# The output projection of two attention layers as three passes over rounded operands instead of one in plain float32

**Profile.** The page is one execution under the profiler, slowest core; times in us unless marked ns, Lnnn a source line. Parts: engine busy times, 40 slices in busy tenths (PEclk is TensorE's granted clock), DMA queues, the critical chain, the costliest instruction groups (busy, mean ns, idle before and its releaser), DMA issues.

```text
span 2088.0 us, 25271 instructions
## 1 busy us (share of the span) xinstructions
PE 1828.1 (88%) x6814; PEld 894.4 (43%) x6815; DVE 1249.5 (60%) x2693; ACT 786.3 (38%) x1486; POOL 626.9 (30%) x588
## 2 busy tenths in 40 slices
PE   5699999999986589999997689999999986699997
PEld 3344444444432334444444344444444434444443
DVE  5666676757442989999996435544545334634333
ACT  3154345434533854545544033233333432211110
POOL 2044325433432046666665211011101002511111
PEclk9799999999988589999999799999999997599999
DMA  5100110000002990000001000000000006432220
GB/s 162 44 31 7 37 36 31 7 16 10 17 1 68 341 376 4 0 0 0 0 0 46 0 1 0 1 0 1 1 0 0 1 1 251 158 89 72 83 82 28
DMA packets 57213, 104.53 MB, mean 50 GB/s; under 512 B 14382, under 2 KB 18478, under 8 KB 55216
## 3 DMA queue, kind: packets, MB, share of 16 engines
q1 hardware_dynamic: 51456, 86.75, 12.6%
q0 software_dynamic: 5680, 16.85, 2.1%
HBM read 51.60 MB, written 53.82 MB: 50 GB/s over the span
## 4 chain that ended last, share of the span: by engine, by line
PE 65%; DVE 11%; issue 11%; POOL 6%; ACT 5%; DMA 0%; DVEq 0%; ACTq 0%; POOLq 0%; SPq 0%
PE bank L520 10%; PE bank L631 10%; PE bank L1527 7%; PE bank L1543 4%; PE bank L1102 3%; PE bank L608 3%; PE bank L600 3%; DVE mtmp L838 3%; PE bank L567 2%; PE bank L604 2%; PE bank L1120 2%; PE bank L1086 2%; PE bank L537 2%; PE bank L573 1%; PE bank L569 1%
## 5 line engine op out<-in xcount | busy, mean ns | idle before, releaser
L520 PE MATMUL bank<-xnT,wq 128*128 128x512 f32 x512 | 251.6, 627 | 4.3 <-DVE mtmp L838 1.5
L339 POOL TENSOR_TENSOR probs<-probs,mk_a 128x512 f32<-128x512 f32 x128 | 162.9, 1299 | 250.6 <-ACT probs L717 250.5
L631 PE MATMUL bank<-wo,attnT 128*128 128x512 f32 x512 | 228.2, 600 | 0.0
L631 PEld LDWEIGHTS bank<-wo,attnT 128*128 128x128 f32 x512 | 98.8, 195 | 112.1 <-issue 107.8
L520 PEld LDWEIGHTS bank<-xnT,wq 128*128 128x128 f32 x512 | 93.1, 196 | 124.5 <-issue 113.1
L1527 PE MATMUL bank<-w_in,mxT 128*128 x312 | 142.6, 600 | 2.1 <-DVE mxT L1593 2.1
L600 PE MATMUL bank<-probs,va 128*32 128x512 f32 x512 | 125.9, 609 | 11.5 <-ACT probs L726 9.8
L719 ACT ACTIVATE probs<-bank 128x512 f32<-128x512 f32 x160 | 87.8, 597 | 123.2 <-PE bank L573 95.0
L361 POOL TENSOR_TENSOR rcl<-rc,rch 128x256 fp32r<-128x256 f32 x32 | 23.3, 728 | 364.0 <-ACT rch L783 364.0
L814 DVE SCALAR_TENSOR_TENSOR ql<-bank,bq,qh 128x512 fp32r<-128x512 f32 x32 | 24.0, 751 | 178.3 <-ACT qh L702 177.3
L1260 DVE MATCH_REPLACE8 Wk<-m,Wk 128x512 f32<-128x512 f32 x192 | 128.2, 675 | 0.0
(11 more groups left out here) (245 smaller groups left out, 3603.5 us busy)
## 6 DMA issues: line engine op xcount, KB each, us to landing
sorted_tokens<-pad_row SPq DMA_DIRECT2D x3, 8514.0 KB, 49.1
x_res<-sorted_tokens SPq DMA_DIRECT2D x39, 258.0 KB, 2.7
sorted_tokens<-pad_row SPq DMA_DIRECT2D x1, 8772.0 KB, 57.6
x_res<-in_x SPq DMA_DIRECT2D x8, 1024.0 KB, 5.5
w_in<-in_w_in SPq DMA_DIRECT2D x8, 1024.0 KB, 14.7
w_down<-in_w_down SPq DMA_DIRECT2D x8, 512.0 KB, 14.9
mk_t<-in_mask SPq DMA_DIRECT2D x8, 308.0 KB, 3.0
wk<-in_wk SPq DMA_DIRECT2D x2, 1024.0 KB, 8.5
```

The costliest lines, as they stand in the source:

```text
L339: pool.tensor_tensor(pr[:, u % 10, :], pr[:, u % 10, :], (mk_a if j < 4 else mk_b)[:], ALU.add)\
L520: mm = pe.matmul(qm(u)[:], wq[:, c, P * q:P * q + P], xnT[:, c, :], start=(c == 0), stop=(c == C - 1), skip_group_check=True)
L631: mm = pe.matmul(out_bank(t)[:], attnT[:, q, P * t:P * t + P], wo[:, q, :], start=(q == 0), stop=(q == QUADS - 1))
```

**Timings so far.**

| what | value |
|---|---|
| median of 3 runs | 2089.44 us (2086.88 to 2090.52) |
| profiled execution, its own time | 2089.74 us |
| its span | 2088.0 us |
| mean granted TensorE clock | 0.932 of full speed |
| TensorE busy (PE) | 1828.1 us, 88% of the span |
| VectorE busy (DVE) | 1249.5 us, 60% |
| ScalarE busy (ACT) | 786.3 us, 38% |
| GpSimd busy (POOL) | 626.9 us, 30% |
| chain that ended last, by engine | PE 65%, DVE 11%, issue 11%, POOL 6%, ACT 5% |
| line 631, the projection, matmul records | 512, 228.2 us busy |

**Computes.**

```python
x = x + L0_xattn(_layernorm(x), ctx_1024, mask, wq, wk, wv, wo)        # mask added to the logits, no biases
x = x + L0_ffn(_layernorm(x), weight, bias, ...)                        # top-k selected columns, sparse branches
x = x + L1_xattn(_layernorm(x), ctx_1024, ctx_1024, W_Q, b_Q, ..., W_O, b_O)
x = x + L1_ffn(_layernorm(x), gate_w, w_gate, w_up, w_down)            # one of 8 experts per row

# an attention stage
logits  = einsum('btnh,bfnh->bnft', k, q * HEAD_DIM ** -0.5) + bias
weights = softmax(logits, axis=-1)
attn    = einsum('bnft,btnh->bfnh', weights, v)
return    einsum('bfnh,nhd->bfd', attn, wo)                             # the output projection (layer 1: + b_O)
```

**Modification.** The projection of each tile and quad becomes three matmuls in float32r: rounded attnT (ah) x rounded wo (woh), ah x remainder of wo (wol), remainder of attnT (al) x woh. ScalarE rounds attnT to ah; GpSimd makes al = attnT - ah, in attnT's own place, and splits wo once per layer, wol in wo's own place. ah lies in a part of the probabilities' buffer. Tiles 0 and 1 run both high passes first and the low passes behind them; tiles 2 and 3 run high and low one after the other. To make room, the padding row lies in a buffer of the sparse stage: it is made and stored to DRAM later, behind that stage's setup, and the bias of the output projection lies in a mask buffer and is loaded once layer 1's keys and values are done.

```diff
         wq = sb("wq", [P, C, D])
-        wo = sb("wo", [P, C, D])
+        same = ExitStack()
+        wo = same.enter_context(nc.sbuf_tensor("wo", [P, C, D], F32))
+        same.close()
+        wol = sb("wo_low", [P, C, D], F32R)
+        woh = sb("wo_high", [P, C, D], F32R)
...
+        lent.enter_context(nc.sbuf_tensor("lent_gap", [P, GW], F32))
+        ah = lent.enter_context(nc.sbuf_tensor("attn_high", [P, QUADS, GW], F32R))
         lent.close()
         pr = work.enter_context(nc.sbuf_tensor("probs", [P, 10, GW], F32))
-        attnT = work.enter_context(nc.sbuf_tensor("attnT", [P, GT, D], F32))
+        attnT = same.enter_context(nc.sbuf_tensor("attnT", [P, GT, D], F32))
+        same.close()
+        al = work.enter_context(nc.sbuf_tensor("attn_low", [P, GT, D], F32R))
...
+        bo = mk_a
...
+        pad_row = lb[:].rearrange("p n d -> p (n d)")[:, 0:ROW]
...
+        def pool_padding(pool):
+
+            pool.wait_ge(sem("bias_lo"), 1)
+            pool.memset(pad_row, 0.0).then_inc(sem("pad_made"), 1)
+            pool.wait_ge(sem("pad_made"), 1)
+            pool.memset(pad_row[:, D + 2:D + 3].bitcast(I32), NOWHERE).then_inc(sem("pad_made"), 1)
...
                 if layer == 1:
                     hold(pool, "a_xn", at(ATT, "a_xn", G, GT))
+                    pool.wait_ge(sem("bo_in"), 16)
                     xg = xr[:, bass.ds(g * GT, GT), :]
...
             def ahead(g, b):
                 rstd(g)
                 rstd(g + 1)
+                pool.tensor_copy(woh[:], wo[:]).then_inc(sem("wo_split"), 1)
+                pool.wait_ge(sem("wo_split"), 2 * layer + 1)
+                pool.tensor_tensor(wol[:], wo[:], woh[:], ALU.subtract).then_inc(sem("wo_split"), 1)
...
                     pool.tensor_tensor(rcl[:, cols], rc[:, cols], rch[:, cols], ALU.subtract)\
                         .then_inc(sem("a_rl"), 1)
+                for q in range(QUADS):
+                    pool.wait_ge(sem("a_ah"), at(ATT, "a_ah", G, q + 1))
+                    pool.tensor_tensor(al[:, q, :], attnT[:, q, :], ah[:, q, :], ALU.subtract)\
+                        .then_inc(sem("a_al"), 1)
...
-            def project(g, tiles):
-                G = layer * GROUPS + g
-                for t in tiles:
-                    for q in range(QUADS):
-                        if t == 0:
-                            pe.wait_ge(sem("a_at"), at(ATT, "a_at", G, q + 2))
-                        mm = pe.matmul(out_bank(t)[:], attnT[:, q, P * t:P * t + P], wo[:, q, :], start=(q == 0),
-                                       stop=(q == QUADS - 1))
-                    mm.then_inc(sem("o_done"), 1)
+            def project_high(g, t):
+
+                G = layer * GROUPS + g
+                if t == 0:
+                    pe.wait_ge(sem("wo_split"), 2 * (layer + 1))
+                for q in range(QUADS):
+                    if t == 0:
+                        pe.wait_ge(sem("a_ah"), at(ATT, "a_ah", G, q + 1))
+                    w = ah[:, q, P * t:P * t + P]
+                    pe.matmul(out_bank(t)[:], w, woh[:, q, :], start=(q == 0), stop=False, skip_group_check=True)
+                    pe.matmul(out_bank(t)[:], w, wol[:, q, :], start=False, stop=False,
+                              skip_group_check=True)
+
+            def project_low(g, t):
+
+                G = layer * GROUPS + g
+                for q in range(QUADS):
+                    if t == 0:
+                        pe.wait_ge(sem("a_al"), at(ATT, "a_al", G, q + 1))
+                    mm = pe.matmul(out_bank(t)[:], al[:, q, P * t:P * t + P], woh[:, q, :],
+                                   start=False, stop=(q == QUADS - 1), skip_group_check=True)
+                mm.then_inc(sem("o_done"), 1)
...
                 spread_sums(g)
-                project(g, (0, 1))
+                project_high(g, 0)
+                project_high(g, 1)
+                project_low(g, 0)
+                project_low(g, 1)
                 if more:
                     turn_max(n)
-                project(g, (2, 3))
+                for t in (2, 3):
+                    project_high(g, t)
+                    project_low(g, t)
...
+                for q in range(QUADS):
+                    act.wait_ge(sem("a_at"), at(ATT, "a_at", G, q + 2))
+                    act.activation(ah[:, q, :], attnT[:, q, :], ACT.Copy).then_inc(sem("a_ah"), 1)
                 if more:
                     high_shift(n)
...
+            sp.wait_ge(sem("pad_made"), 2)
             for r in range(E // 2):
...
+            sp.wait_ge(sem("slots_zeroed"), 16 * (E // 2))
             sp.sem_inc(sem("ffn_over"), 1)
             sp.wait_ge(sem("ffn_over"), 5)
             load_qo(1)
+            sp.wait_ge(sem("kv_over"), 8)
+            sp.dma_start(bo[:], bo1.partition_broadcast(P)).then_inc(sem("bo_in"), 16)
```

More of the change, by code:

```diff
@@ L54 @@
            a_mt=1, a_mh=1, sc_done=20, a_ev=20, a_sm=20, p_done=20, pv_done=4, a_raw=8, a_cs=2, a_rc=2, a_rh=2, a_rl=2,
-           spread=4, a_at=4, o_done=4, o_free=4, o_bn=4, o_mv=4)
+           spread=4, a_at=4, a_ah=4, a_al=4, o_done=4, o_free=4, o_bn=4, o_mv=4)
 STAT = dict(t_xn=4, t_tp=4, t_te=4, t_xc=8, t_cp=2, t_gs=2)
@@ L99, in program @@
         zero = sb("zero", [P, C])
-        pad_row = sb("pad_row", [P, ROW])
         bn = sb("bn", [P, GT, 6])
@@ L133, in program @@
         bq = sb("bq", [P, C])
-        bo = sb("bo", [P, D])
         mx = sb("mx", [P, GT, H])
@@ L160, in program @@
         kf = work.enter_context(nc.sbuf_tensor("kf", [P, 2, KEYS], F32))
-        work.enter_context(nc.sbuf_tensor("beyond", [P, 12046], F32))
+        work.enter_context(nc.sbuf_tensor("beyond", [P, 11026], F32))
         ctx_sb = work.enter_context(nc.sbuf_tensor("ctxT", [P, B, C, KEYS], F32))
@@ L272, in pool_constants @@
             pool.memset(zero[:], 0.0).then_inc(sem("const"), 1)
-            pool.memset(pad_row[:], 0.0).then_inc(sem("c_0"), 1)
             pool.memset(expo[:], -0.5).then_inc(sem("const"), 1)
             pool.memset(eps_c[:], EPS).then_inc(sem("const"), 1)
-            pool.wait_ge(sem("c_0"), 2)
-            pool.memset(pad_row[:, D + 2:D + 3].bitcast(I32), NOWHERE).then_inc(sem("const"), 1)
+            pool.wait_ge(sem("c_0"), 1)
             pool.affine_select(out=ident[:], in_=ident[:], compare_op=ALU.not_equal, fill=1.0, base=0,
@@ L387, in pe_kv @@
             pe.wait_ge(sem("k_in"), (layer + 1) * 32)
-            pe.wait_ge(sem("const"), 5)
+            pe.wait_ge(sem("const"), 4)
             for b in range(B):
@@ L475, in enter_groups @@
             if layer == 1:
-                eng.wait_ge(sem("qo_bias_in"), 32)
+                eng.wait_ge(sem("qo_bias_in"), 16)
         def pe_att_start(pe, layer):
@@ L1673, in load_qo @@
                     sp.dma_start(bq[:], bq1).then_inc(sem("qo_bias_in"), 16)
-                    sp.dma_start(bo[:], bo1.partition_broadcast(P)).then_inc(sem("qo_bias_in"), 16)
             load_kv(0)
@@ L1725, in _ @@
                 rows = xs_dram[r * REGION:last, :].rearrange("(t p) d -> p t d", p=P)
-                sp.dma_start(rows, pad_row[:].unsqueeze(1).broadcast_to([P, (last - r * REGION) // P, ROW]))\
+                sp.dma_start(rows, pad_row.unsqueeze(1).broadcast_to([P, (last - r * REGION) // P, ROW]))\
                     .then_inc(sem("slots_zeroed"), 16)
+            sp.wait_ge(sem("slots_zeroed"), 16 * (E // 2))
             sp.sem_inc(sem("ffn_over"), 1)
@@ L1741, in _ @@
             pool_att(pool, 0)
-            leave(pool, "att0_over", "a_rl", 2 * GROUPS)
+            leave(pool, "att0_over", "a_al", QUADS * GROUPS)
             pool_all_rstd(pool, 0)
             pool_batch_norm(pool)
+            pool_padding(pool)
             pool_ffn_group(pool, 0, None)
@@ L1755, in _ @@
             pool_att(pool, 1)
-            leave(pool, "att1_over", "a_xb", 8)
+            leave(pool, "att1_over", "a_al", 2 * QUADS * GROUPS)
             pool_all_rstd(pool, 1)
@@ L1804, in _ @@
             act_att(act, 0)
-            leave(act, "att0_over", "a_rh", 2 * GROUPS)
+            leave(act, "att0_over", "a_ah", QUADS * GROUPS)
             act.sem_inc(sem("t_te"), 4)
@@ L1825, in _ @@
             act_att(act, 1)
-            leave(act, "att1_over", "a_rh", 4 * GROUPS)
+            leave(act, "att1_over", "a_ah", 2 * QUADS * GROUPS)
             act.sem_inc(sem("g_te"), 4)
```

**Effect.** Run time went down by 1.1%.

| | before | after |
|---|---|---|
| median of 4 runs, timed together | 2088.16 us | 2067.66 us (2066.2 to 2068.8) |
| ratio of the times, 95% interval | | 0.9893 (0.988 to 0.9906) |
| the same kernels timed a second time | 2090.63 us | 2066.90 us; 0.9887 (0.987 to 0.9903) |
| profiled execution, its own time | 2089.74 us | 2068.03 us |
| its span | 2088.0 us | 2066.2 us |

The account below looks back on a forecast made before the run. TensorE was taken to bound both attention layers almost everywhere. Half behind the transposed maxima -20 us, half ahead in layer 1 -9, late bias and layer starts +1: -28 us, giving 2061 us, between 2048 and 2076.

Parts of the forecast that it names:

- Price of a matmul: Projection: plain float32 matmul 0.86 us, three rounded passes about 0.70 us; a half falls from 6.87 to 5.64 us.
- Half behind the maxima on the path, half ahead of them hidden in layer 0: Behind the transposed maxima: 1.2 us saved in each of 16 groups, 20 us; ahead of them in layer 0: nothing.
- Layer 0, 1.2 us a group: Layer 0 groups: only the half behind the transposed maxima saves, 1.2 us; ahead, VectorE's mx_rows is awaited until 451.1 anyway.
- Layer 1, 2.3 us a group: Layer 1, 8 groups: 1.2 us saved behind the transposed maxima, plus about 1.1 us ahead of them, the latter 9 us.
- GpSimd's remainders do not stall the group: Remainders at most 1.46 us a chunk; rival: 2.9 us beside VectorE, some 2 us net lost per group, about 2122 us.
- Rehousing of padding rows and bias costs nothing: Later padding rows hide in the sparse stage; late bias shares a 1 us charge with the start of both layers.
- The split of wo hides in the start, 1 us charged: Some 8 to 10 us of GpSimd per layer hide behind first group's queries and maxima; 1 us covers starts and late bias.

**Why the prediction was right, and which of its terms was off.**

The prediction was 2061 us, 2048 to 2076, that is 28 us less; measured were 2067.66 us, 20.5 less, and in a second timing 2066.90 us, 23.7 less. The main cause of the gain is the one forecast: three passes over rounded operands cost TensorE less than one in plain float32 (5.60 us instead of 6.87 for half of a group's projection), and half of the projection lies on the path of every group. Most of what is missing from the 28 us was lost at the start of layer 0, where 1 us was charged and 5 to 6.7 us were paid.

- **Price of a matmul: right.** A plain float32 matmul of 128x128 by 128x512 steps by 0.86 us, one in float32r by 0.235 us, so three cost 0.70 us. The half of the projection behind the transposed maxima (tiles 2 and 3) went from 6.87 to 5.60 us. The Trainium skill, "FP8 and Floating Point Precision", section "TensorE Precision Notes", says that true FP32 takes four passes (high and low of both operands); the traces agree, 0.86 / 0.235 = 3.7. The change drops the fourth product, low x low.
- **Half behind the maxima on the path, half ahead of them hidden in layer 0: right.** With 8 of the 24 rounded matmuls behind the maxima taken out, the kernel took 2037.16 us, its span 30 us less than the changed kernel's, all of their 8 x 16 x 0.235 = 30 us. With the same number taken out ahead of the maxima it took 2064.61 us in one timing and 2070.85 us in another, against 2066.90 to 2067.66 us for the changed kernel, no difference that the timings can tell: TensorE then waits for GpSimd's last remainder and, in layer 0, for VectorE's maxima.
- **Layer 0, 1.2 us a group: about right on average.** Seven groups took 8.2 us less in one trace of the changed kernel and 6.3 less in another, 1.17 and 0.90 each. In the first they are uneven (from 1.0 us more in the first group to 2.2 less in the third), which goes with TensorE's clock: it has a half-speed stretch in nearly every group, 3.4 or 6.8 us long. That the first trace hits 1.2 so closely is in part luck. The last group with the setup behind it took only 0.3 us less (1.1 in the second trace), though its own projection went from 13.3 to 11.4 us: 84.1 us of this stretch ran at half speed before and 93.8 us after.
- **Layer 1, 2.3 us a group: right.** A steady group went from 67.29 to 65.11 us, 2.2 less. The seven groups with the last one and the sort behind it took 12.9 + 5.5 = 18.4 us less, and 20.6 in the second trace; forecast were 10 + 9 = 19. The sum is nearer than its parts: the first group gained nothing in the first trace (1.0 us in the second), and the last with the sort gained 5.5 us, of which its projection gave 2.8 us (14.4 to 11.6) and the second half of the projection before it 1.1. Where the other 1.6 us come from was not tested; TensorE ran 74.2 us of that stretch at half speed before and 70.8 us after.
- **GpSimd's remainders do not stall the group: right.** Beside VectorE's maxima they took 1275 to 1312 ns each, not twice that. But they end only just ahead of where TensorE needs them: in every steady group of layer 1 the last one ends 0.2 us before the matmul that reads it, in layer 0 between 0.2 and 1.6 us before. With 1.9 us less TensorE work in front of them that slack is gone. The forecast had not worked out so narrow a margin, so that no stall came is partly luck.
- **Rehousing of padding rows and bias costs nothing: right.** With the rehousing alone the kernel took 2093.63 us against 2092.8 us before it, ratio 1.0006 (0.9996 to 1.0015).
- **The split of wo hides in the start, 1 us charged: this step failed.** The start of layer 0 took 6.7 us more, 5.0 in the second trace. It was priced by the question whether GpSimd has time, and it has (the split takes 6.4 us, where 8 to 10 were estimated); what was not asked is what VectorE does meanwhile. While GpSimd rounds wo (1.89 us) and subtracts (4.55 us), VectorE's normalising of group 1, four operations from SBUF to SBUF, takes 7.41 us instead of 1.91, and TensorE's shifts, the queries and the maxima behind it all slip. With the split held back by one wait until that normalising is done, the first maxima came at 97.8 us (before: 97.5, changed kernel: 104.2) and the kernel took 2062.90 us, 0.9855 of before, 30 us less, close to the 28 forecast. The warning stood in the trace of the kernel before: there too, in six groups of layer 0, two of these four operations took 1.5 us instead of 0.54 beside GpSimd's mask additions.

In layer 1 the same split cost nothing: there GpSimd first adds the bias to 512 rows for 4.5 us, after the normalising, and so comes to wo later, beside VectorE's maxima. The start of layer 1 took 86.0 us in the second trace of the changed kernel, as before the change and as with the split held back.

Of the differences by stretches in the first trace, +2.0 us in the sparse stage and -3.6 us at the start of layer 1 are chance: in a second trace of the same kernel neither was there. Where the half-speed stretches fall thus moved single stages by 2 to 4 us; why they fall where they do was not looked into.

**What to carry to other kernels.**

Price a plain float32 matmul against float32r by the steps of the chain, then ask for each piece of TensorE work what is waited for behind it: here the half behind the transposed maxima saved its full price in both layers, and the half ahead of them saved about 1 us a group in layer 1 and nothing in layer 0, where VectorE's maxima are waited for anyway. New work on GpSimd has two prices, its own time and what it does to VectorE's operations beside it: look up in the trace which of VectorE's operations already run long beside GpSimd (here tensor_scalar from SBUF to SBUF, and tensor_tensor with both inputs in SBUF), and place the long GpSimd operation beside VectorE work that keeps its length (here what reads PSUM, and the reductions). A one-off of 6 us at a start costs as much as three to five groups gain.

**What the runs showed of the hardware that was not expected.**

VectorE's tensor_scalar from SBUF to SBUF (0.54 us) took up to 4.71 us beside a GpSimd subtraction of 4.55 us: it waits to the end of the other (78.59 us for GpSimd's end, 78.88 us for its own) and does not merely slow down. The Trainium skill, "SBUF — State Buffer", section "SBUF: two separate sides", calls the port pair between the two an exclusive lock, held for the whole instruction by whichever starts first; of VectorE's operations it names those in a 2-port mode and those with two SBUF inputs. The traces agree in both layers on the waiting to the end (1862, 4711 and about 1500 ns for tensor_scalar in layer 0); which mode tensor_scalar ran in, no run here shows. A second case lies in layer 1, where VectorE joins its maxima from two SBUF operands while the last remainder is made:

```profile
1593.25 5.04 POOL L382 TENSOR_TENSOR attn_low<-attnT,attn_high 128x512 fp32r<-128x512 f32 x4 [2.92 <-ACT attn_high L827]
...
1597.05 1.33 DVE L893 TENSOR_TENSOR mx<-mx,mxb 128x64 f32<-128x64 f32 x1
```

This takes 1.33 us where the kernel before has 224 to 227 ns, and it ends within 0.1 us of GpSimd's end; so it does in seven of the eight groups of layer 1 (1312 to 1326 ns). It costs nothing here, because mx_rows is still ready half a microsecond before TensorE comes to it. Operations that read PSUM were not touched: the product of attnT, line 956 (678 to 690 ns), and layer 1's first steps of the maxima (679 to 684 ns) kept their length beside GpSimd's operations. Some operations from SBUF to SBUF were not touched either: layer 0's reductions of the masked scores, which have one SBUF input, took 686 to 689 ns beside GpSimd as elsewhere.

TensorE's clock fell to its lower level (1.2 GHz) once in nearly every group of layer 0, after TensorE had stood idle for 2.3 to 2.5 us waiting for qh behind VectorE's reciprocals, and stayed there for 3.4 or 6.8 us; one group of before and one of after in the view by windows (the clock is the third number from the end, 0.95 and 0.98):

```profile
236.00:308.00 72.00, 68.29 (x284) 32.72 (x284) 48.84 (x80) 32.81 (x60) 28.16 (x24) 0.95 0.08 26
```

```profile
244.00:314.00 70.00, 65.05 (x303) 34.90 (x303) 48.84 (x80) 35.27 (x64) 33.26 (x28) 0.98 0.09 27
```

In the first trace the change shortened this stretch in some groups and brought it into another that had none; single groups of layer 0 took between 1.0 us more and 2.2 us less.
